# One of eight row-maximum subtractions of each attention job moved to an accumulating DMA

### What does this kernel compute?

```python
def gat_layer(x, graph, W, b):
    h = x @ W
    s = jnp.einsum('bnd,bmd->bnm', h, h) * graph
    s = jnp.where(s == 0.0, NEG_INF, s)
    a = jax.nn.softmax(s, axis=2)
    return jnp.einsum('bnm,bmd->bnd', a, h) + b
...
x = _layernorm(x + _L0_gnn_ref(x, adj, adj, L0_gnn_weight, L0_gnn_bias), axis=-1)
x = _layernorm(x + _L1_gnn_ref(x, adj, L1_gnn_Wh, L1_gnn_bh, L1_gnn_W_out, L1_gnn_b_out), axis=-1)
```

### What does the change do?

The maxima are copied with the scale -1, so `max_b` holds their negatives and the subtractions become additions. POOL adds it for tiles 0 to 6 of a job as before. For tile 7 POOL issues, right after the addition for tile 1 and ahead of `normalise`, a DMA of `max_b` (128 x 1024 float32) onto the tile's place in the ring with `accum_op=add`. ACT's Exp of tile 7 waits for that DMA's semaphore, as does the reuse of `max_b`.

```diff
             def spread_max(j):
 
                 sp.wait_ge(s_mst, 16 * (j + 1))
-                wait(sp, s_sub, NT * (j - 1))
+                wait(sp, s_sub, (NT - 1) * (j - 1))
+                wait(sp, s_dsub, 16 * (j - 1))
...
             def exp_tile(g):
-                if g % 2 == 1:
-                    act.wait_ge(s_sub, g + 1)
+                if g % NT == NT - 1:
+                    act.wait_ge(s_dsub, 16 * (g // NT + 1))
+                    nc.scalar.activation(place(g), place(g), ACT.Exp).then_inc(s_exp, 1)
+                elif g % 2 == 1:
+                    act.wait_ge(s_sub, shifted(g))
...
-                nc.scalar.activation(max_rows[0:NT, j % 2], small[0:NT, 1, 0:P], ACT.Copy).then_inc(s_mr, 1)
+                nc.scalar.activation(max_rows[0:NT, j % 2], small[0:NT, 1, 0:P], ACT.Copy,
+                                     scale=-1.0).then_inc(s_mr, 1)
...
+            def shift_by_dma(j):
+
+                g = NT * j + NT - 1
+                pool.wait_ge(s_mxb[j % 2], 16 * (j // 2 + 1))
+                pool.wait_ge(s_b, g + 1)
+                wait(pool, s_dsub, 16 * j)
+                pool.dma_start(place(g), max_b[:, j % 2], accum_op=ALU.add).then_inc(s_dsub, 16)
...
-                nc.gpsimd.tensor_tensor(place(g), place(g), max_b[:, j % 2], ALU.subtract).then_inc(s_sub, 1)
+                nc.gpsimd.tensor_tensor(place(g), place(g), max_b[:, j % 2], ALU.add).then_inc(s_sub, 1)
...
-                if 0 <= g - LAG_SUB < TILES:
+                if 0 <= g - LAG_SUB < TILES and (g - LAG_SUB) % NT < NT - 1:
                     shift_tile(g - LAG_SUB)
+                    if (g - LAG_SUB) % NT == 1:
+                        shift_by_dma((g - LAG_SUB) // NT)
```

More of the change, by code:

```diff
@@ L591, in attention @@
         s_sub = sem("shifted")
+        s_dsub = sem("shifted_by_dma")
         s_abs = sem("magnitude_ready")
@@ L637, in part, with shifted @@
             return slice(a * C, (a + 1) * C)
+        def shifted(g):
+            return (NT - 1) * (g // NT) + g % NT + 1
         def place(g):
```

### What did one profiled run look like?

One profiled execution on the slowest core, in us unless ns is written; L12 is line 12 of the kernel. 1 busy time (PEld: TensorE's weight loads), 2 busy tenths in 40 slices (PEclk: granted clock), 3 DMA queues, 4 the chain that ended last, 5 costly groups with the idle time before them and its releaser, 6 DMA issues.

```text
span 1845.3 us, 22240 instructions
## 1 busy us (share of the span) xinstructions
PE 1654.8 (90%) x7658; PEld 606.9 (33%) x7658; DVE 1599.8 (87%) x2113; ACT 1066.5 (58%) x1199; POOL 1492.5 (81%) x723
## 2 busy tenths in 40 slices
PE   3997289999999999999999999999999998888774
PEld 3785123333233333333333333333333332222221
DVE  2557699999999999999999999999999998777765
ACT  2100046767677776776777677777777666534342
POOL 0214269999999999999999999999999988847474
PEclk9998699999999999999999999999999999999997
DMA  7001101111111111111111111111111112121111
GB/s 164 1 10 25 23 24 47 47 36 41 42 47 41 45 38 47 47 41 36 48 47 42 36 47 53 36 36 53 47 36 37 52 58 68 38 75 40 47 40 34
DMA packets 85237, 81.69 MB, mean 44 GB/s; under 512 B 58818, under 2 KB 61442, under 8 KB 85124
## 3 DMA queue, kind: packets, MB, share of 16 engines
q1 hardware_dynamic: 73748, 76.88, 13.4%
q10 hardware_dynamic: 11376, 3.38, 1.2%
HBM read 73.11 MB, written 7.11 MB: 43 GB/s over the span
## 4 chain that ended last, share of the span: by engine, by line
PE 28%; DVE 20%; POOL 14%; issue 13%; DMA 9%; ACT 4%; SPq 1%; POOLq 0%; DVEq 0%
DVE junk L1146 12%; POOL ring L1011 11%; PE scores L791 10%; PE mixed L818 9%; DMA recip_scratch<-recip 3%; DMA recip_b<-recip_scratch 3%; DVE ring L1150 3%; PE scores L798 3%; DMA max_b<-max_scratch 2%; POOL mixed_n L1018 2%; PE extra L822 2%; ACT ring L935 2%; PE extra L850 2%; PE small L776 2%; DVE acted L1055 1%
## 5 line engine op out<-in xcount | busy, mean ns | idle before, releaser
L1011 POOL TENSOR_TENSOR ring<-ring,max_b 128x1024 f32<-128x1024 f32 x576 | 1349.3, 2378 | 68.2 <-DMA max_b<-max_scratch 65.9
L1146 DVE CUSTOM_DVE_ANT_0 junk<-scores,graph 128x1024 bf16<-128x1024 f32 x576 | 700.9, 1217 | 79.2 <-PE scores L791 75.9
L1150 DVE SCALAR_TENSOR_TENSOR ring<-scores,graph_turned 128x1024 f32<-128x1024 f32 x576 | 702.6, 1220 | 0.0
L791 PE MATMUL scores<-x_turned,y 64*128 64x512 f32 x2304 | 621.2, 626 | 11.3 <-DVE ring L1150 10.2
L818 PE MATMUL mixed<-ring,x_rows 128*64 128x512 f32 x2304 | 561.3, 601 | 50.7 <-DVE mixed_n L1079 34.8
L930 ACT ACTIVATE ring<-ring 128x1024 f32<-128x1024 f32 x288 | 304.2, 1056 | 298.6 <-POOL ring L1011 296.9
L791 PEld LDWEIGHTS scores<-x_turned,y 64*128 64x128 f32 x2304 | 184.5, 186 | 404.4 <-issue 219.7
L938 ACT ACTIVATE ring<-ring 128x1024 f32<-128x1024 f32 x288 | 300.7, 1044 | 0.0
L935 ACT ACTIVATE ring<-ring 128x1024 f32<-128x1024 f32 x288 | 300.0, 1042 | 0.0
L818 PEld LDWEIGHTS mixed<-ring,x_rows 128*64 128x64 f32 x2304 | 160.5, 138 | 282.2 <-issue 151.3
L798 PE MATMUL scores<-mask,far 128*64 128x512 fp8e4 x1152 | 179.7, 392 | 0.0
(11 more groups left out here) (133 smaller groups left out, 893.7 us busy)
## 6 DMA issues: line engine op xcount, KB each, us to landing
max_b<-max_scratch SPq DMA_DIRECT2D x72, 512.0 KB, 3.6
recip_b<-recip_scratch SPq DMA_DIRECT2D x128, 128.0 KB, 2.8
graph<-in_adj SPq DMA_DIRECT2D x8, 512.0 KB, 8.5
y<-h_scratch SPq DMA_DIRECT2D x32, 128.0 KB, 3.1
x<-in_x ACTq DMA_DIRECT2D x8, 256.0 KB, 5.4
x_scratch<-rows SPq DMA_DIRECT2D x8, 256.0 KB, 2.5
x_rows<-x_scratch SPq DMA_DIRECT2D x16, 128.0 KB, 2.5
sum_scratch<-mixed_s SPq DMA_DIRECT2D x128, 2.0 KB
```

The source lines that it names most:

```text
L791: last = nc.tensor.matmul(scores[:, g % 2, half(a)], y[part(a), j % 2, t * P:(t + 1) * P], x_turned[part(a), n % 2], start=True, stop=(t % ...
L1011: nc.gpsimd.tensor_tensor(place(g), place(g), max_b[:, j % 2], ALU.subtract).then_inc(s_sub, 1)
L1146: nc.vector.tensor_tensor_reduce(out=junk[:], in0=scores[:, g % 2], in1=graph[:, t], scale=1.0, scalar=LOWEST, op0=ALU.mult, op1=ALU.max, ...
L1150: nc.vector.scalar_tensor_tensor(out=place(g), in0=scores[:, g % 2], scalar=TINY, in1=turned[:, t], op0=ALU.add, op1=ALU.mult).then_inc(s_ ...
```

### How long did it take before?

| what | before |
|---|---|
| median of 3 runs | 1844.81 us (1843.23 to 1847.75) |
| profiled execution, its own time | 1847.08 us |
| span of its profile | 1845.3 us |
| mean granted TensorE clock | 0.971 |
| PE busy | 1654.8 us, 90% |
| DVE busy | 1599.8 us, 87% |
| POOL busy | 1492.5 us, 81% |
| ACT busy | 1066.5 us, 58% |

### Did it help?

Change in run time: +2.0%.

| | before | after |
|---|---|---|
| median | 1844.63 us (4 runs) | 1881.14 us (4 runs, 1879.71 to 1883.25) |
| span of the profile | 1845.3 us | 1879.4 us |
| POOL busy | 1492.5 us | 1385.6 us |
| PE busy | 1654.8 us | 1655.6 us |

The ratio is 1.0196, with a 95% interval of 1.0179 to 1.0214: the kernel became 36.5 us slower. POOL's busy time fell by only 107 us: its rows count the issues of the accumulating DMA, 63 us in 72 rows, as busy. PE's did not change.

What follows compares the result with a forecast made beforehand. Head jobs were taken as bound by POOL, PE and DVE, nearly full at once; with POOL relieved, a third of PE's open 31 us, 10 us, comes off, giving 1834 us, range 1812 to 1866 us.

Steps and rivals of the forecast that it cites:

- POOL has no reserve: Head jobs: POOL has 19.94 us of work per 19.98 us job, so a disturbed job is not caught up.
- 10 us: Head jobs: expected gain of the change, a third of the 31 us that PE leaves open.
- The size of the issue: On POOL: issuing the DMA takes 1 to 1.5 us, three to four times the 0.34 us of SP's issue.
- Its rival: On POOL: issue takes 4 us, a job needs 21.6 us, time 1,945 us; chance of slower by over 0.3%: 0.30.
- its milder end: On POOL: the rival's case of an issue taking 3 us, ending near 1,885 us; no separate chance given.
- 2.6 us are free: Normalisation on POOL: ended at 906.88 us, its product began at 909.47 us, so the issue's delay has 2.6 us free.
- PE leaves only 2.4%: Head jobs, 1,280 us: PE, not relieved by the change, leaves 2.4% open, 31 us.
- The DMA's landing should not matter.: Tile 7's accumulation after tile 1: lands in 7 to 11 us, while the addition for tile 6 ends 13 us later.

### Why was the prediction wrong?

**The main cause.** The DMA's issue holds POOL for 0.81 us, between the additions for tiles 1 and 2, inside a loop that set the length of a job. The loop runs from the spread of the maxima over POOL's tiles 0 to 4 and ACT's Abs of tile 4 and Exp of tile 3 to ACT's copy of the next maxima and back to their spread. It was about 20.2 us where a median job took 20.13, and became 21.05 us; 59 jobs grew by 31.3 us in sum, most of the 36.5 us by which the kernel became slower (1844.6 to 1881.1). The subtraction taken away is the job's last one, outside that loop, so nothing came off it. A DMA at the same place that adds 8 columns instead of 1024 took 1880.7 us, as the change did (1881.1 us). Two issues at the same place took 1931.3 us. With ACT's copy of the maxima moved ahead of Abs and Exp, and nothing else, the changed kernel took 1849.8 us.

**"POOL has no reserve", so less work on POOL should gain: the first step that failed.** POOL had 19.94 us of work in a job of 19.98 us, and this was read as the limit whose relief would bring 10 us. But PE, with 19.92 us, and a loop of waits of 20.2 us were about as long, and stayed. With the last tile's subtraction left out and no DMA in its place, the kernel took 1841.1 us against 1843.7, 0.2% faster, 2.7 us and not 10; 2.21 us of the 2.34 us returned as POOL's wait for the next maxima. That wait could have been foreseen: in a job of the kernel before, POOL already waited for the maxima ahead of tile 0:

```profile
881.07 4.70 POOL L1011 TENSOR_TENSOR ring<-ring,max_b 128x1024 f32<-128x1024 f32 x2 [0.30 <-DMA max_b<-max_scratch]
```

The chain of waits, followed once round a job, shows the loop; the busy shares do not.

**The size of the issue.** The prediction put the time that the DMA's issue takes from POOL at 1 to 1.5 us, three to four times an issue by SP, which is this row of the kernel before:

```profile
917.30 0.34 SPq L674 DMA_DIRECT2D max_b<-max_scratch  x1
```

Its rival, a loss because the issue takes 3 to 4 us and fills POOL, gave 1,885 to 1,945 us. The chain shows 0.81 us, less than either. The rival had the right direction and the wrong mechanism, and that its milder end lies near the measured 1881.1 us is luck: POOL never ran out of time; it idles 2.6 us in each job after the change.

**"2.6 us are free" behind the issue: the step that failed and made a loss of it.** The prediction let the issue delay the normalisation by up to 2.6 us at no cost, because PE's product that needs it began that much later. This slack nearly held: PE and its weight loads waited for the normalisation 4.9 us in all, over the 64 jobs that have one, against 1.7 us before. What suffers is another: the additions for tiles 2 to 4, also behind the issue, which ACT awaits before it copies the maxima. They have no slack in the loop, and the median job grew by 0.92 us, about the issue's 0.81. Only one successor of the delayed work had been looked at.

**"PE leaves only 2.4%" and "10 us".** The gain was put at a third of the 31 us in which PE is idle during the head jobs. The ceiling was drawn from busy shares; the gain within it rested on no chain. PE's busy time fell instead, from 195.17 to 189.81 us in 200.

**"The DMA's landing should not matter."** This held where the change put it: it lands in 4.5 us (7 to 11 had been allowed), and with 8 columns in place of 1024 the time is the same. It does not hold elsewhere: issued behind tile 4, the full accumulation made the 4 KB store of the maxima take 2.37 us instead of 1.19, and the kernel 1902.8 us; with 8 columns it took 1842.1 us there. The Trainium skill, "DMA: Bandwidth & Descriptors", section "Queues, rings and completion order", says that each DMA engine takes turns between its queues a packet at a time. That agrees with a small store held up on another queue; no run here splits the 1.2 us into its parts.

**What stays open.** Whether a full accumulation could be placed so that it neither stands in the loop nor meets the store or the spread was not tried; by the run without any shift of tile 7, about 0.2% is what could be won by this alone. How much of the pace of the kernel before is due to the loop, and how much to PE and DVE beside it, was not separated. The changed kernel with ACT's copy first still lost 6 us to the kernel before; one job of it reads 20.45 us with the issue in the chain, but the chain takes that way in only 20 of some 58 jobs, and the cause of the 6 us stays open.

### What carries over to other kernels?

Before work is taken off a busy engine, follow the chain of waits once round the steady period and ask whether that piece lies in the loop: work behind the last step that the loop needs is worth only the slack it leaves, however full the engine is. An issue placed in the loop that sets the pace cost its whole time here, so list everything that follows it on the engine, not only the first consumer that comes to mind. A large DMA off the critical path can hold up a tiny one on it, as it did here once: look at what is in flight when the small one is issued.

### What did the runs show of the hardware?

- An issue of an accumulating DMA took POOL 0.81 us in the chain (0.87 in its row), for 4 KB of each of 128 partitions and for 32 bytes alike; two of them took 1.74 us in the chain shown (median 1.70). SP's issue of the plain 512 KB spread read 0.34 us. The Trainium skill, "DMA: Bandwidth & Descriptors", section "Anatomy of one DMA — SWDGE (gpsimd) path", counts the generation of descriptors, "small, variable", into a fixed cost of about 2 us, most of it the receipt that the data has landed. The accumulation of 8 columns agrees in total: it landed 2.0 us after its issue. No run here splits these 2 us; what cost the kernel time was how long the issue held POOL.
- The accumulation of 512 KB within SBUF landed in 4.5 us, that of 4 KB (8 columns) in 2.0 us, the spread of 512 KB from DRAM in 3.6 us.
- The recorded duration of the additions rose (group mean 2378 to 2528 ns) without their getting slower: three in a row advance the chain by 6.97 us after and by 6.98 us before. Records that overlap their neighbours are not to be read here as a slower instruction.
